# A transformer layer on one core: new operation orders and lags on four engines in the attention stage, one bias matmul, and one remainder in four on GpSimd

## The chip, the core and the metric

The kernel runs on one NeuronCore of a Trainium2 chip. The metric is the time of one execution on the device, in microseconds (us). The engines are TensorE (PE), VectorE (DVE), ScalarE (ACT), GpSimd (POOL) and SyncE (SP), which here issues transfers. Each engine executes its own queue of instructions in order and meets the others at semaphores: a wait at the head of a queue holds back everything behind it.

## The reference

Sixteen batches of 512 rows of 128 numbers go through an attention layer and a mixture of experts:

```python
x = x + _layernorm(attn(_layernorm(x)))
x = x + _layernorm(ffn(_layernorm(x)))
# attn, 16 heads of 8: k = softmax(k over the rows); kv = k^T v; out = silu(q) kv
#   out = (_layernorm(out) * g + b) * sigmoid(two small linear maps of x)
#   out = out @ w_out.T + b_out
# ffn: 8 experts of width 512, the best 2 per row, at most `capacity` rows per expert
#   routed = sum over chosen experts of weight * (silu(x rg) * (x ru)) rd
#   shared = silu(x sg) * (x su) @ sd      (width 1024, every row)
```

Each row must learn its place among the rows of its expert before it can be sent there.

## The kernel before, in words

The program has three stages; between them all engines meet. In the **attention stage** a batch of 512 rows lies as four tiles of 128 rows, and it goes through: the first layernorm and its turn to columns (`xn`, `xn_t`); keys, queries and gate (`k_in`, `q_in`, `g_in`); the maximum of the keys (`kmax`), a bias from it (`kbias`), the exponent (`exp`, whose turned form PE makes by `transposes(small_ps, ek_t)`); the product of keys and values (`kv`, `a_t`, `kvm`); the attended output and its norm (`on`, squares of `oy_ps`); its affine form times the gate (`u`); the projection with the bias `b_out` (`y_ps`), a norm, the residual (`res`) and one more norm (`xf`); its turned form (`xf_hi`, `xf_lo`); router logits, the two best experts (`top`), their one-hot form (`one_hot`, `mask`), ranks (PE) and places (`slot_now`); and last the scatter of the rows to their slots in DRAM, eight indirect transfers per batch that POOL issues, each one an instruction of POOL.

Every product of two full-precision tensors is done as three passes on halves: with a high part and a low part (the remainder), lo*hi + hi*lo + hi*hi. The high part is a copy by ACT (`high`), the remainder a subtraction by DVE or POOL (`low`). In this stage the **shared expert** of the batches is computed as well, as filler: a pair of steps takes one batch through eight chunks, four per step, each with `gate` and `up` (PE), `silu` (ACT), `hidden` (DVE, the product), `high` and `low`, and `down` (PE). Of the four remainders per step `low` runs on POOL for chunks 1 and 3 and on DVE for chunks 0 and 2 (semaphores `hlo_even` and `hlo_odd`). All inverse square roots are powers on POOL (`rs12` for x and the output row, `rs3` for y, `rs4` for the residual, `rs_o` for the attention's output), each after its variance on DVE (`ve12`, `ve3`, `ve4`, `ve_o`).

Each engine's queue is written as a function `step(h, i, q)`: with i the step, it attends batch i, projects batch i−1 and routes batch i−2; three lags, the same on every engine. Steps 0 to 3 and 14 to 17 are written out with constants, steps 4 to 13 are a hardware loop with two steps in its body:

```python
for i in range(4):
    step(i // 2, i, i % 2)
with fori(2, B // 2 - 1) as h:
    step(h, h * 2, 0)
    step(h, h * 2 + 1, 1)
for i in range(B - 2, B + 2):
    step(i // 2, i, i % 2)
```

The late steps have an order of their own (`late`, in which some operations come earlier). The loads are issued by SP: x of batch 0, the weights, x of batch 1 and 2, the shared expert's weights, then x of batch i+2 when the statistics of batch i−1 are done; in the middle of the stage it also clears buffers in DRAM. The shared expert's raw weights first land in `wide`, which is also the buffer of the attention's temporaries (`a_wide`); `low_shared` on POOL and `high_shared` on ACT split them.

The **expert stage** and the **final stage** follow. Their code is the same before and after.

## Time and profile before

| | |
|---|---|
| median of 3 runs | 731.84 us (731.38 to 732.8) |
| the profiled execution | 730.77 us, of which the span in the trace is 729.0 us |
| granted TensorE clock, mean | 0.959 of full speed |
| busy share: PE, DVE, ACT, POOL | 89%, 79%, 62%, 60% |
| first to third key maximum, steady steps, drain, later stages | 48.51, 265.16, 62.27, 353.06 us |

A busy share is a mean over the whole span. The stretches of the last line are cut at the starts of an instruction that comes once per batch, the maximum of the keys, which is the first work of DVE in a step. A step is the distance of two such starts.

### The profile page before, as it was taken

Reading aid. Unit: us, or ns where it says so; the run is one execution under the profiler, and the core shown is the slowest. Engines: PE = TensorE matmul, PEld = TensorE weight load, DVE = VectorE, ACT = ScalarE, POOL = GpSimd, SP = SyncE. Lnnn points to the kernel's source line nnn. Section 1 sums busy time; section 2 is a strip of 40 time slices with the busy share of each in tenths; the row PEclk is TensorE's granted clock in tenths of the full one; section 3 lists DMA queues with packets and bytes.
Section 4 is the critical chain, followed back from the end, with each engine's and each line's share of the span. In section 5 each row is a group of like instructions: output and inputs, shape, how many; then the busy total and the mean of one; then the engine's idle time right before and its main releaser. Section 6 shows DMA issues by size and latency. Waiting matters only on the chain. (4 is left out here: it accounts for less than half of the span.)

```text
span 729.0 us, 13632 instructions
## 1 busy us (share of the span) xinstructions
PE 648.1 (89%) x3284; PEld 492.3 (68%) x3284; DVE 576.3 (79%) x1920; ACT 454.1 (62%) x1111; POOL 434.1 (60%) x389
## 2 busy tenths in 40 slices
PE   4678999999999899997839999999999999999991
PEld 2345666666666566674628888888888778777770
DVE  5659998888889888877736787877776579999994
ACT  3556677776767576773426676666666566666661
POOL 3524788777777778777641576767667543333331
PEclk9769999999999999999878999999999999999995
DMA  7701222221211600000012233133310032222221
GB/s 231 309 9 47 67 74 74 73 69 69 69 54 37 212 8 8 8 8 5 4 38 73 89 110 90 62 105 101 101 51 33 33 107 104 95 93 86 86 86 44
DMA packets 29865, 55.12 MB, mean 76 GB/s; under 512 B 6370, under 2 KB 13522, under 8 KB 29826
## 3 DMA queue, kind: packets, MB, share of 16 engines
q1 hardware_dynamic: 23170, 44.11, 18.6%
q0 software_dynamic: 6656, 10.57, 4.1%
q8 instruction: 15, 0.25, 0.1%
q14 instruction: 24, 0.20, 0.1%
HBM read 26.16 MB, written 31.78 MB: 79 GB/s over the span
## 5 line engine op out<-in xcount | busy, mean ns | idle before, releaser
L368 POOL DMA_INDIRECT slot_x<-a_wide,a_slot_now x128 | 133.9, 1046 | 61.2 <-issue 37.0
L1129 POOL DMA_INDIRECT routed_y<-y_rows,dest x80 | 91.7, 1146 | 22.5 <-issue 17.9
L356 POOL TENSOR_TENSOR a_rs<-a_ve,mhalf 128x4 f32<-128x4 f32 (+1 forms) x52 | 67.3, 1295 | 38.2 <-DVE a_ve L774 22.3
L1493 DVE TENSOR_TENSOR hid<-gated,bank 128x512 f32<-128x512 f32 (+1 forms) x96 | 57.2, 596 | 40.5 <-PE bank L1681 30.4
L1309 ACT ACTIVATE gated<-bank 128x512 f32<-128x512 f32 (+1 forms) x96 | 50.6, 527 | 59.9 <-PE bank L1681 58.2
L1679 PE MATMUL bank<-xf_hi,xf_lo 128*128 128x512 f32 (+1 forms) x192 | 71.2, 371 | 1.4 <-DVE xf_lo L1484 1.4
L1453 POOL TENSOR_TENSOR h_lo<-hid,h_hi 128x512 fp32r<-128x512 f32 x24 | 34.2, 1425 | 63.4 <-ACT h_hi L1362 63.4
L1426 POOL TENSOR_TENSOR h_lo<-hid,h_hi 128x512 fp32r<-128x512 f32 (+1 forms) x32 | 32.6, 1018 | 63.4 <-ACT h_hi L1316 60.2
L1680 PE MATMUL bank<-xf_lo,xf_hi 128*128 128x512 f32 (+1 forms) x192 | 69.0, 359 | 0.0
L1681 PE MATMUL bank<-xf_hi 128*128 128x512 f32 (+1 forms) x192 | 68.9, 359 | 0.0
L1369 ACT ACTIVATE gated<-bank 128x512 f32<-128x512 f32 x64 | 37.9, 592 | 38.2 <-PE bank L1748 38.0
L918 PE MATMUL bank<-xf_hi,s_lo 128*128 (+1 forms) x128 | 55.3, 432 | 3.5 <-DVE a_wide L580 3.3
L1565 DVE TENSOR_TENSOR hid<-gated,bank 128x512 f32<-128x512 f32 x64 | 43.2, 681 | 16.8 <-POOL h_lo L1453 10.0
L1316 ACT ACTIVATE h_hi<-hid 128x512 fp32r<-128x512 f32 (+1 forms) x96 | 53.1, 553 | 4.8 <-DVE hid L1493 4.6
L1746 PE MATMUL bank<-xf_hi,s_lo 128*128 (+1 forms) x128 | 51.2, 400 | 0.0
L920 PE MATMUL bank<-xf_hi,s_hi 128*128 (+1 forms) x128 | 51.1, 399 | 0.0
L919 PE MATMUL bank<-xf_lo,s_hi 128*128 (+1 forms) x128 | 51.0, 399 | 0.0
L1748 PE MATMUL bank<-xf_hi,s_hi 128*128 (+1 forms) x128 | 50.7, 396 | 0.0
L1747 PE MATMUL bank<-xf_lo,s_hi 128*128 (+1 forms) x128 | 50.7, 396 | 0.0
L1362 ACT ACTIVATE h_hi<-hid 128x512 fp32r<-128x512 f32 x64 | 40.1, 626 | 12.7 <-DVE hid L1565 12.5
L580 DVE TENSOR_TENSOR a_wide<-a_wide,bank 128x512 f32<-128x512 f32 x64 | 43.8, 684 | 1.9 <-PE bank L920 1.3
L434 ACT ACTIVATE a_wide<-bank 128x512 f32<-128x512 f32 x64 | 38.1, 595 | 11.1 <-DVE a_wide L580 9.5
(212 smaller groups left out, 1956.7 us busy)
## 6 DMA issues: line engine op xcount, KB each, us to landing
routed_y<-shared SPq DMA_DIRECT2D x16, 512.0 KB
routed<-routed_y SPq DMA_DIRECT2D x16, 512.0 KB, 3.5
slot_x<-a_wide SPq DMA_DIRECT2D x10, 524.0 KB, 6.6
xg<-slot_x SPq DMA_DIRECT2D x16, 262.0 KB, 2.7
res<-x SPq DMA_DIRECT2D x16, 256.0 KB, 3.0
out<-fin SPq DMA_DIRECT2D x16, 256.0 KB, 2.0
slot_x<-a_wide,a_slot_now POOLq DMA_INDIRECT x128
raw<-rg SPq DMA_DIRECT2D x8, 256.0 KB, 2.8
```

Source lines behind the costliest of these rows:

```text
L356: g.tensor_tensor(dst[:, 0:width], src[:, 0:width], mhalf[:, 0:width], ALU.pow).then_inc(S[done], 1)
L368: g.indirect_dma_start(out=slot_x, out_offset=bass.IndirectOffsetOnAxis(ap=slot_now[q][:, c:c + 1], axis=0), in_=row_of(xf[q], c % J), in_ ...
L918: mm(dst, s_lo[:, wa:wa + P], a_hi, start=start, stop=False)
L919: mm(dst, s_hi[:, wa:wa + P], a_lo, start=False, stop=False)
L920: return mm(dst, s_hi[:, wa:wa + P], a_hi, start=False, stop=stop)
L1129: g.indirect_dma_start(out=routed_y, out_offset=bass.IndirectOffsetOnAxis(ap=dest[k][:, j:j + 1], axis=0), in_=y_rows[k % 2][:, j * H:(j + ...
L1316: nc.scalar.activation(h_hi[c % RING][:, 0:n], hid[c % 2][:, 0:n], ACT.Copy).then_inc(R["r_hhi"], 1)
L1493: v.tensor_tensor(hid[c % 2][:, 0:n], gated[c % 2][:, 0:n], up_ps[c % 2][:, 0:n], ALU.mult).then_inc(R["r_hid"], 1)
L1679: mm(dst, w_lo[q][:, wa:wa + P], a_hi, start=start, stop=False)
L1680: mm(dst, w_hi[q][:, wa:wa + P], a_lo, start=False, stop=False)
L1681: return mm(dst, w_hi[q][:, wa:wa + P], a_hi, start=False, stop=stop)
L1746: mm(dst, s_lo[:, wa:wa + P], a_hi, start=start, stop=False)
```

## The change

It only touches the attention stage. In place of three lags common to all engines, each operation is a small function and has a lag of its own on its engine: in step i PE computes the keys, the queries and the gate of batch i+1 and turns its exponent, ACT computes that exponent, DVE does the places of batch i−3, and so on. `turns` gives the tests (`live(lag)`: is batch i−lag one of the sixteen) and the chunk that belongs to a lag. Steps run from −3 to 19; −3 to 3 and 12 to 19 are written out, 4 to 11 are the loop. The steps that are written out have no separate order any more, but carry further waits (`ready`) for buffers whose readers are in other steps. Of four remainders per step one is on POOL (`POOL_LOWS`), three on DVE. The output bias is one matmul over 33 rows, in which rows 0 and 32 hold its high and low part and `pick` has ones in these rows and zeros in the others. The raw weights of the shared expert land in `shared`; squares go to a `scratch` of their own; `ve12` is split into `ve1` and `ve2`; seven small weights lie in the first buffer of the expert weights, and SP issues the load of those only when DVE's set-up is done.

The diff at its core (in the four new step functions what they replace is shown for POOL alone; indentation is cut):

```diff
--- before.py
+++ after.py
+POOL_LOWS = (3,)
+def ready(eng, name, count, most=B):
+    need(eng, S[name], min(count, most) if isinstance(count, int) else count)
+def low_ready(eng, m, c):
+    m, c = (m, c) if c >= 0 else (m - 1, c + CS)
+    own = [x for x in range(4) if (x in POOL_LOWS) == (c % 4 in POOL_LOWS)]
+    need(eng, S["hlo_p" if c % 4 in POOL_LOWS else "hlo_v"],
+         m * (2 * len(own)) + c // 4 * len(own) + own.index(c % 4) + 1)
 def steps(fori, step):
 
-    for i in range(4):
+    for i in range(-3, 4):
         step(i // 2, i, i % 2)
-    with fori(2, B // 2 - 1) as h:
+    with fori(2, (B - 4) // 2) as h:
         step(h, h * 2, 0)
         step(h, h * 2 + 1, 1)
-    for i in range(B - 2, B + 2):
+    for i in range(B - 4, B + 4):
         step(i // 2, i, i % 2)
 
-def stages(i):
-    if not isinstance(i, int):
-        return (True,) * 7
-    return i < B, 1 <= i <= B, i >= 2, i >= 2, i + 1 < B, i + 2 < B, i >= 3
+def turns(h, i, q):
+    static = isinstance(i, int)
+    live = lambda lag: not static or 0 <= i - lag < B
+    live_x = lambda lag: not static or 0 <= i - lag < B + 4
+    first = lambda lag: static and i == lag
+    last_of = lambda lag: (q - lag) % 2 == 1
+    chunk = lambda lag, c: (h + (q - lag) // 2, (q - lag) % 2 * 4 + c)
+    return live, live_x, first, last_of, chunk
...
-s_raw = wide[:, 0:3 * IS]
+s_raw = shared[:, 0:3 * IS]
+scratch = sb1("scratch", [P, N])
...
-        if isinstance(i, int) and i == 0:
+        live, live_x, first, last_of, chunk = turns(h, i, q)
+        if live(0):
+            power_out(i)
+        if live(2):
+            scatter(i - 2, (q - 2) % 2, (0, 1, 2))
+        if live_x(-2):
+            power_x(i + 2)
+        if live(2):
+            scatter(i - 2, (q - 2) % 2, (3, 4))
+            low(*chunk(2, 3))
+        if live(0):
+            power_y(i)
+        if live(2):
+            scatter(i - 2, (q - 2) % 2, (5,))
+        if first(-1):
             low_shared(0)
-        if isinstance(i, int) and i == 3:
-            g.wait_ge(S["filled"], 16 * FILLS)
-        if routed:
-            g.wait_ge(S["slot_now"], i - 2)
-            alone(g)
-            scatter(1 - q, range(0, 5))
-        if routed and not (isinstance(i, int) and i >= B):
-            low(h - 1 - (1 - q), 4 * (1 - q) + 3)
-        if project:
-            power(rs3, ve3, "ve3", "rs3", i - 1, J)
-        if routed:
-            scatter(1 - q, range(5, 8))
-        if project:
-            power(rs4, ve4, "ve4", "rs4", i - 1, J)
-        if share and not (isinstance(i, int) and i >= B):
-            low(h - 1, 4 * q + 1)
-        if attend:
-            power(rs_o, ve_o, "ve_o", "rs_o", i, J)
-        if ahead:
-            g.wait_ge(S["xn"], i + 2)
-        if not (isinstance(i, int) and i > B):
-            power(rs, ve, "ve12", "rs12", i + 2, 2 * J)
-        if isinstance(i, int) and i == 0:
+        if live(2):
+            scatter(i - 2, (q - 2) % 2, (6,))
+        if first(0):
+            low_shared(2)
+        if live(2):
+            scatter(i - 2, (q - 2) % 2, (7,))
+        if first(-1):
             low_shared(1)
-            low_shared(2)
+        if live(0):
+            power_res(i)
...
-            for part in (bo_lo, bo_hi):
-                mm(oy_ps[:, :], ones_r[:, :], part[:, :].rearrange("p (o h) -> p o h", o=1)
-                   .broadcast_to([1, J, H]), start=(part is bo_lo), stop=False, skip_group_check=True)
+        mm(oy_ps[:, :], pick[:, :], bo_parts[:, :].rearrange("p (o h) -> p o h", o=1)
+           .broadcast_to([LO + 1, J, H]), start=True, stop=False, skip_group_check=True)
...
--- in @block.scalar
+    def step(h, i, q):
+        live, live_x, first, last_of, chunk = turns(h, i, q)
...
+            high_shared(1)
+        if live(2):
+            high(*chunk(2, 0))
+            silu(*chunk(2, 2))
+        if live(-1):
+            turned_xn(i + 1)
+        if first(-1):
+            round_weights()
+        if live(0):
+            squares_of_out(i)
...
+            output_bias_high()
+        if live(4):
+            if last_of(4):
+                shared_in(h + (q - 4) // 2)
+        if live(3):
+            weight_tanh(i - 3)
+        if live(-1):
+            exponent(i + 1)
+        if live(2):
+            high(*chunk(2, 1))
+        if live(-1):
+            exp_in(i + 1)
+        if live(1):
+            features_high(i - 1)
+        if live(2):
+            silu(*chunk(2, 3))
+        if live(-1):
+            gate_tanh(i + 1, (q + 1) % 2)
+        if live(2):
+            high(*chunk(2, 2))
+        if live(0):
+            affine_out(i)
+        if live(1):
+            logits_turned(i - 1)
+        if live(2):
...
--- in @block.vector
+    def step(h, i, q):
+        live, live_x, first, last_of, chunk = turns(h, i, q)
+        if live(0):
+            key_max(i)
+        if live(3):
+            slots_of(i - 3, (q - 3) % 2)
+        if live(0):
+            key_bias(i)
+        if live(1):
+            variance_of_out(i - 1)
+        if live(2):
+            features(i - 2, h + (q - 2) // 2, (q - 2) % 2)
+            squared_scale(i - 2)
+        if live(-2):
+            moments_of_x(i + 2, (q + 2) % 2)
+        if live(3):
+            low(*chunk(3, 0))
+        if live(1):
+            normalise_out(i - 1)
+        if first(1):
+            output_bias_low()
+        if live(3):
+            variance_of_row(i - 3)
+            hidden(*chunk(3, 2))
+        if live(2):
+            features_low(i - 2)
+        if live(-3):
+            stats_of_x(i + 3, h + (q + 3) // 2, (q + 3) % 2)
+        if live(3):
+            low(*chunk(3, 1))
+        if live(4):
+            weights_of(i - 4)
+        if live(3):
+            distance(i - 3)
+        if live(0):
+            one_over_sum(i)
+            weighted_x_in(i)
+        if live(3):
+            hidden(*chunk(3, 3))
+            low(*chunk(3, 2))
+        if live(1):
+            gated_output(i - 1, (q - 1) % 2)
+        if live(2):
+            mean_square(i - 2)
+        if live(-1):
+            normalise_x(i + 1, (q + 1) % 2)
+        if first(-1):
+            gate_weights_in()
+        if live(2):
+            logits_in(i - 2)
+            top_of(i - 2)
+            hidden(*chunk(2, 0))
+            top_experts(i - 2)
+        if live(0):
+            kv_scaled(i)
+        if live(2):
+            experts_in_rows(i - 2, (q - 2) % 2)
+        if live(1):
+            variance_of_y(i - 1)
+        if live(0):
+            kv_in_heads(i)
+        if first(-1):
...
+        if live(2):
+            chosen_experts(i - 2)
+            hidden(*chunk(2, 1))
+        if live(1):
+            add_residual(i - 1)
+        if live(2):
+            places_of(i - 2)
+        if live(1):
+            stats_of_res(i - 1)
+        if live(2):
+            pick_places(i - 2)
+        if live(1):
+            moments_of_res(i - 1)
+        if live(-2):
+            variance_of_x(i + 2, (q + 2) % 2)
+        if live(1):
+            variance_of_res(i - 1)
+        if live(3):
+            logit_distance(i - 3)
...
--- in @block.tensor
+    def step(h, i, q):
+        live, live_x, first, last_of, chunk = turns(h, i, q)
+        if live(4):
+            down(*chunk(4, 3))
+        if live(3):
+            up(*chunk(3, 3))
+        if live(0):
+            weighted_x(i)
+        if live(1):
+            turn_output(i - 1)
+        if live(2):
+            logits(i - 2)
+            gate(*chunk(2, 0))
+            up(*chunk(2, 0))
+            logits_in_rows(i - 2)
+        if live(1):
+            projected(i - 1)
+        if live(0):
+            key_values(i)
+        if live(2):
+            gate(*chunk(2, 1))
+        if live(3):
+            down(*chunk(3, 0))
+        if live(2):
+            up(*chunk(2, 1))
+        if live(3):
+            down(*chunk(3, 1))
+        if live(2):
+            gate(*chunk(2, 2))
+            ranks(i - 2)
+        if live(-1):
             turn_xn(i + 1)
...
+        if first(-1):
+            gate_weights()
+        if live(4):
+            if last_of(4):
+                shared_rows(h + (q - 4) // 2, i)
+        if live(0):
+            attended(i)
+        if live(-1):
+            keys(i + 1)
+        if live(2):
+            up(*chunk(2, 2))
+            gate(*chunk(2, 3))
+        if live(3):
+            down(*chunk(3, 2))
+        if live(-1):
+            queries(i + 1)
+            turn_exp(i + 1, h + (q - 3) // 2)
+        if live(1):
+            turn_features(i - 1, (q - 1) % 2)
+        if live(-1):
+            gating(i + 1)
```

The order that results, at three places. Names in the rows are those of semaphores (in `waits`) and of buffers; `a_` marks this stage's buffers and `bank` is any PSUM bank.

ACT, around the exponent of the keys, in the loop's body. Before, at the start of the body:

```order
L474 ACT_TABLE_LOAD
L474 ACTIVATE a_ek_t,a_ksum<-bank,a_kbias 128x512 [waits kbias]
L478 ACTIVATE a_wide<-bank,a_lnb,a_lng 128x512 [waits onT_ps]
L422 ACTIVATE a_ek<-bank 128x512 [waits ekT_ps]
```

After, in the first half of the body:

```order
L459 ACTIVATE a_xn_t<-bank 128x512 [waits xnT_ps]
L463 ACTIVATE a_scratch,a_ssq_o<-bank 128x128 [waits out_ps]
L463 ACTIVATE a_scratch,a_ssq_o<-bank 128x128 x3
L70 REGISTER_ALU
L531 ACTIVATE a_tw<-a_dls 128x4 [waits dls]
L473 ACT_TABLE_LOAD [waits kbias]
L473 ACTIVATE a_ek_t,a_ksum<-bank,a_kbias 128x512 [waits k_in]
```

The exponent stood first in the step, with its table load ahead of the wait for `kbias`; now it stands behind the squares and the weight's tanh, and the load itself waits for `kbias`.

POOL, the second half of the loop's body, one step. Before:

```order
L368 DMA slot_x<-a_wide,a_slot_now 10240x131 [waits slot_now]
L368 DMA slot_x<-a_wide,a_slot_now 10240x131 x4
L360 REGISTER_ALU
L362 TENSOR_TENSOR a_h_lo<-a_wide,a_h_hi 128x512 [waits down,hhi]
L356 TENSOR_TENSOR a_rs<-a_ve,mhalf 128x4 [waits ve3]
L368 DMA slot_x<-a_wide,a_slot_now 10240x131 x3
L356 TENSOR_TENSOR a_rs<-a_ve,mhalf 128x4 [waits ve4]
L360 REGISTER_ALU
L362 TENSOR_TENSOR a_h_lo<-a_wide,a_h_hi 128x512 [waits down,hhi]
L356 TENSOR_TENSOR a_rs_o<-a_ve_o,mhalf 128x4 [waits ve_o]
L355 REGISTER_ALU [waits xn]
L356 TENSOR_TENSOR a_rs<-a_ve,mhalf 128x8 [waits ve12]
```

After:

```order
L389 TENSOR_TENSOR a_rs_o<-a_ve_o,mhalf 128x4 [waits ve_o]
L413 DMA slot_x<-a_wide,a_slot_now 10240x131 [waits slot_now]
L413 DMA slot_x<-a_wide,a_slot_now 10240x131 x2
L70 REGISTER_ALU [waits ve2]
L398 TENSOR_TENSOR a_rs<-a_ve,mhalf 128x8 [waits ve1]
L413 DMA slot_x<-a_wide,a_slot_now 10240x131 x2
L401 REGISTER_ALU
L403 TENSOR_TENSOR a_h_lo<-a_wide,a_h_hi 128x512 [waits down,hhi]
L376 TENSOR_TENSOR a_rs<-a_ve,mhalf 128x4 [waits ve3]
L413 DMA slot_x<-a_wide,a_slot_now 10240x131 x3
L383 TENSOR_TENSOR a_rs<-a_ve,mhalf 128x4 [waits ve4]
```

The scatters (L368 before, L413 after) stood in groups of five and three; in the loop they now stand in groups of three, two and three, with the power for x and the output row (L398), and the remainder and the power for y, between. One of two remainders is gone, and the power for the attention's output (L389) is first.

PE, from the attended output to the turn of the exponent. Before, these operations are apart; the stretch of the body with the exponent's turn (L909 with `a_ek_t`) and the bias (L1031) reads:

```order
L918 MATMUL bank<-xf_hi,s_lo 128x512 [waits hid]
L919 MATMUL bank<-xf_lo,s_hi 128x512
L920 MATMUL bank<-xf_hi,s_hi 128x512
L909 MATMUL bank<-ident,a_ek_t 128x128 [waits kvn,exp]
L909 MATMUL bank<-ident,a_ek_t 128x128 x3
L1027 MATMUL bank<-a_xn_t,a_wg 128x512
L1031 MATMUL bank<-a_bo_lo,a_ones_r 128x512 [waits u]
L1031 MATMUL bank<-a_bo_hi,a_ones_r 128x512
L1034 MATMUL bank<-a_wo_c,a_wide 128x128 x4
L1041 MATMUL bank<-a_ek,a_xn 128x128 [waits ek]
L1041 MATMUL bank<-a_ek,a_xn 128x128 x3
```

After, the turn of the next batch (L1096 with `a_xn`), the attended output (L1223), the keys (L1162) and the queries (L1168) of the next batch and the turn of its exponent stand close together:

```order
L1096 MATMUL bank<-ident,a_xn 128x128 [waits xn]
L1096 MATMUL bank<-ident,a_xn 128x128 x3
L1223 MATMUL bank<-a_kvm,a_q_t 128x128 [waits res,silu_q,kvm]
L1223 MATMUL bank<-a_kvm,a_q_t 128x128 x3
L1162 MATMUL bank<-a_xn_t,a_wqkv 128x512 [waits xnT,place]
L1100 MATMUL bank<-xf_hi,s_lo 128x512 [waits hid]
L1101 MATMUL bank<-xf_lo,s_hi 128x512
L1102 MATMUL bank<-xf_hi,s_hi 128x512
```

and, one chunk's product later:

```order
L1100 MATMUL bank<-a_h_hi,s_lo 128x512 [waits hlo_v]
L1101 MATMUL bank<-a_h_lo,s_hi 128x512
L1102 MATMUL bank<-a_h_hi,s_hi 128x512
L1168 MATMUL bank<-a_xn_t,a_wqkv 128x512
L1096 MATMUL bank<-ident,a_ek_t 128x128 [waits yr,exp]
L1096 MATMUL bank<-ident,a_ek_t 128x128 x3
L1259 MATMUL bank<-ident,a_wide 128x128 [waits xf]
L1259 MATMUL bank<-ident,a_wide 128x128 x3
```

The turn of the exponent waited at the start of the step for the exponent of the same step's keys; it is now at the end of the step in which the keys are made, behind two chunks' products and a third, and the turn of `xf` (L1259) follows it.

## Rows read from the trace of the kernel before

**Rows 1.** The trace by windows: span, busy time of each engine, clock, DMA share, GB/s.
```profile
core 0: us, PE busy (x) PEld busy (x) DVE busy (x) ACT busy (x) POOL busy (x), PEclk, DMA share, GB/s
0.00:48.51 48.51, 27.11 (x93) 16.75 (x94) 29.20 (x107) 21.56 (x51) 20.55 (x29) 0.79 0.57 205
48.51:313.67 265.16, 244.60 (x1330) 171.56 (x1329) 233.98 (x1067) 185.49 (x479) 194.72 (x173) 0.99 0.19 60
313.67:375.94 62.27, 47.23 (x230) 32.58 (x230) 41.14 (x181) 28.19 (x71) 46.22 (x42) 0.92 0.03 6
375.94:729.00 353.06, 329.13 (x1632) 271.40 (x1632) 271.99 (x567) 218.86 (x512) 172.61 (x145) 0.96 0.25 82
190.50:210.71 20.21, 18.83 (x101) 13.04 (x101) 18.18 (x85) 14.46 (x37) 15.70 (x14) 1.00 0.21 65
```

**Rows 2.** Timeline of DVE, two of the sixteen key maxima: start, duration (us), instruction.
```profile
210.71 0.68 DVE L713 TENSOR_REDUCE a_kmax<-bank 128x1 f32<-128x512 f32 x1
...
313.67 0.68 DVE L713 TENSOR_REDUCE a_kmax<-bank 128x1 f32<-128x512 f32 x1
```

**Rows 3.** Timeline of DVE, a loop step; brackets: idle before, and who ended it.
```profile
193.01 0.69 DVE L728 SCALAR_TENSOR_TENSOR a_wide<-a_tg,a_wide 128x512 f32<-128x512 f32 x1 [0.85 <-ACT a_wide L478]
...
196.73 0.29 DVE L753 COPY a_a_t<-bank 128x128 f32<-128x128 f32 x1 [0.91 <-PE bank L1041]
```

**Rows 4.** Timeline of PE, the end of that step and the next.
```profile
206.79 0.19 PE L969 MATMUL bank<-a_takenb,a_onesb 128*128 128x32 bf16 x1 [1.02 <-DVE a_mask L670]
...
212.05 0.39 PE L918 MATMUL bank<-xf_hi,s_lo 128*128 x1
212.28 0.39 PE L919 MATMUL bank<-xf_lo,s_hi 128*128 x1
...
214.14 0.49 PE L1031 MATMUL bank<-a_bo_lo,a_ones_r 1*128 1x512 f32 x1
214.47 0.39 PE L1031 MATMUL bank<-a_bo_hi,a_ones_r 1*128 1x512 f32 x1
```

**Rows 5.** Timeline of ACT, the end of that step.
```profile
208.78 0.60 ACT L422 ACTIVATE xf_hi<-bank 128x512 f32 x1 [2.92 <-PE bank L914]
209.40 1.28 ACT L474 ACT_TABLE_LOAD   x1
211.74 0.69 ACT L474 ACTIVATE a_ek_t<-bank,a_kbias 128x512 f32<-128x512 f32 x1 [1.05 <-DVE a_kbias L715]
```

**Rows 6.** Timeline of DVE, the one-hot pair in that step and in the drain.
```profile
205.21 1.31 DVE L663 TENSOR_TENSOR a_oh<-a_expert_id,a_wide 128x32 bf16<-128x32 f32 x2
...
357.98 0.29 DVE L663 TENSOR_TENSOR a_oh<-a_expert_id,a_wide 128x32 bf16<-128x32 f32 x2
```

**Rows 7.** Timeline of POOL, the same step.
```profile
205.10 1.26 POOL L362 TENSOR_TENSOR a_h_lo<-a_wide,a_h_hi 128x512 fp32r<-128x512 f32 x1
...
207.65 1.70 POOL L356 TENSOR_TENSOR a_rs<-a_ve,mhalf 128x8 f32<-128x8 f32 x1
...
212.43 0.97 POOL L368 DMA_INDIRECT slot_x<-a_wide,a_slot_now  x1 [0.30 <-issue]
```

**Rows 8.** Timelines of SP's queue, DVE and PE in the start.
```profile
6.22 0.91 SPq L285 DMA_DIRECT2D res<-x  x2
...
7.56 1.12 DVE L609 TENSOR_SCALAR a_xn<-res,a_mv,a_rs 128x128 f32<-128x128 f32 x4 [1.85 <-POOL a_rs L356]
...
28.93 2.72 DVE L728 SCALAR_TENSOR_TENSOR a_wide<-a_tg,a_wide 128x512 f32<-128x512 f32 x1 [2.42 <-POOL s_lo L376]
...
45.66 1.11 PE L914 MATMUL bank<-ident,a_wide 128*128 128x128 f32 x4 [2.54 <-DVE a_wide L863]
```

**Rows 9.** The page, DMA issues: KB each, median us from issue to landing.
```profile
res<-x SPq DMA_DIRECT2D x16, 256.0 KB, 3.0
```

**Rows 10.** Timelines of POOL and DVE in the drain.
```profile
335.63 1.27 POOL L368 DMA_INDIRECT slot_x<-a_wide,a_slot_now  x1 [0.30 <-issue]
...
360.07 0.20 DVE L631 TENSOR_SCALAR a_slot_now<-a_slotf 128x8 uint32<-128x8 f32 x1
...
372.61 1.70 POOL L356 TENSOR_TENSOR a_rs<-a_ve,mhalf 128x8 f32<-128x8 f32 x1
```

1120 lines of the change are left out of this document (583 added, 537 removed).

## Prediction

> **What bounds the kernel now.** I read the stretches first [rows 1]. The attention stage is 375.9 of 729.0 us: 48.5 us until the third batch's key maximum (`a_kmax`, one per batch), 265.2 us for thirteen more steps, 62.3 us of drain. The expert and shared stages after it (353.1 us) have the same code before and after, line for line, so the change can only move the first three. In the steady part the last row of [rows 1], which ends at a start of `a_kmax` [rows 2], is one step, 20.21 us. In it PE is busy 18.83, DVE 18.18, POOL 15.70, ACT 14.46. No engine fills the step: PE and DVE wait for each other in turn. DVE stands 0.85 us before `u` for the affine result of ACT and 0.91 us before `a_a_t` for PE [rows 3]; PE stands 1.02 us before the ranks for the mask of DVE [rows 4]. The reader is to see that these are order waits: each engine is idle while it has other work, queued behind the waiting instruction. A further loss shows in durations, not as a wait: the two one-hot comparisons take 1.31 us for the pair in the steady part and 0.29 in the drain [rows 6]. The long pair begins at 205.21 and lasts until 206.5, when the remainder (`a_h_lo`) that POOL began at 205.10 ends [rows 7]. In the drain POOL only scatters at that time.
>
> The Trainium skill, "SBUF — State Buffer", section "Who interferes with whom", says that a Vector instruction with two SBUF inputs contends with a GpSimd instruction that reads SBUF, and the later one blocks until the first is done. The trace agrees in these rows.
>
> **The steady step, engine by engine.** *DVE*: of four remainders per step DVE does two now and three afterwards. One is 0.69 us long and, back to back, some 0.6 us of the engine's time (estimate from starts in the same stretch): +0.6. The POOL remainder that covered the one-hot pair goes; the one that stays stands in the new order between two groups of scatters and the power for y. By my count of the queue it falls beside `max_index`, which has one input: −1.02 us, the excess of the pair. Work per step: 18.18 + 0.6 − 1.0 = 17.8 us. *PE*: one bias pass of two goes, at the pitch of 0.33 us between the two [rows 4], so 18.83 − 0.33 = 18.5. Matmul ends are modelled, so that is an upper value; counted by the starts of the same step, PE has about 17.7 us of passes. *POOL*: 15.70 − 1.26 = 14.4 busy, plus eight gaps of 0.30 between scatters [rows 7], 16.8. It must then stand about 1 us for `ve3`, whose power stands ahead of three scatters and of the power for `rs4`: 17.8. *ACT*: two table loads as before, 14.5.
>
> **The loop through the engines.** In the new order `attended` (which waits for `res`) and the keys of the next batch stand together on PE, and DVE's next step starts with that batch's key maximum. So the loop is: maximum 0.7, slots 0.2 (now between maximum and bias), bias 0.3, then ACT. Before, the table load of 1.28 us (start 209.40) ran while ACT waited anyway, and the exponent followed the bias with a wait of 1.05 us [rows 5]. The order shows the load behind the wait for `kbias` now, so 1.28 and the exponent's 0.69 are both on the loop: what was covered is exposed. Then PE, from the turn of the exponent to the end of the next keys: everything but three products and the queries. A product is three passes of 0.23 (pitch of [rows 4]), the queries two of some 0.43, together 3.0 us, so 18.5 − 3.0 = 15.5 by busy time, 14.7 by starts. With some 0.3 us for hand-overs: 0.7 + 0.2 + 0.3 + 1.28 + 0.69 + 0.3 + 14.7 to 15.5 = 18.2 to 19.0. Four limits lie between 17.8 and 19.0, so little slack is left for any of them. I take 18.5 us, the upper PE figure and the middle of the loop. For its bounds: 17.8, if all fits, and 19.8, if POOL's remainder still collides with a long DVE operation.
>
> Here a rule speaks against the change. The Trainium skill, "ScalarE: Activation LUTs", section "What ACT_TABLE_LOAD costs", puts a drain of about 1.38 us beside the load of 1.28. By it the loop would be 19.6 to 20.4 and the gain nearly gone. The row shows the load starting 0.02 us after the activation ahead of it and no idle time for a drain, so the measurement decides: 1.28.
>
> Steady part: 13 x 18.5 = 240.5 us. The thirteen steps now take 265.2 where 13 x 20.21 is 262.7, so 2.4 us come from a burst of clearing transfers in the middle that stays. 242.9 us against 265.2: **−22.3**.
>
> **The start.** Later: the variance of batch 0 now stands behind the statistics of batch 1, whose load SP issues only from 6.2 us on [rows 8]. With about 3 us to landing (the profile's median for `res`, [rows 9]), 0.8 of statistics and 1.7 of power, `a_xn` of batch 0 starts near 12 instead of 7.56: +4.5 on the first maximum. Two weight splits of POOL stand ahead of the power for the first output. Earlier: `u` of batch 0 waits 2.42 us for such a split and then takes 2.72 instead of 0.69 beside the next; the weights no longer share its buffer, so the wait falls away. PE's wait of 2.54 us for `xf` stands ahead of the keys of batch 2 [rows 8], and afterwards behind them. −2.4 − 2.0 − 2.5 + 4.5 gives −2.4, and I take −2, with ±4, since the granted clock here is 0.79 as a mean [rows 1] and PE may be cold longer.
>
> **The drain.** Last maximum to the next stage takes 62.3 us. The last batch's slots come 46.4 us after the last maximum (360.07 in [rows 10] against 313.67 in [rows 2]). Later POOL is the bound: eight scatters per batch at 1.27, ended by the last power, at 374.3 [rows 10]. New: slots of batch 14 after one step of 18.5 and a thin one of about 15, at +33.7; POOL then needs 8 x 1.29 + 1.70 + 1.26 = 13.3 per batch, twice: +60.3, and some 1.6 to 3.3 until the last writes have landed and all engines meet: about 62.3, so **0**, ±2. The ordering of the drain was written out apart before; it now follows the steady order, two steps longer, but its last steps hold only shared work, beside the scatters.
>
> **Static steps.** Of the thirteen, five are now written out instead of looped, with up to seven waits ahead of an instruction. No row shows a wait long satisfied as idle time, so nothing is charged; if each step lost 0.5 us to them, it would be +2.5.
>
> **Sum.** 729.0 − 22.3 − 2 + 0 = 704.7 us of span; the profiled execution took 730.77, 1.8 above its span: 706.5. The median of the runs is 731.84, 1.1 above that execution: 707.5. I say **707**.
>
> **Rivals.**
> - *All fits* (0.12): step 17.8, the starts' count for PE, start −4: 707 − 9 − 2 = 696. For it: every busy time allows it. Against: four limits within 1 us.
> - *Collision stays* (0.20): POOL's remainder meets `u`, `kvh` or the one-hot pair, all with two SBUF inputs. POOL's place drifts with its scatters. Step 19.5 to 19.8: 720 to 724.
> - *POOL becomes the bound, slower than before* (0.09). Each wait for `ve3` and `ve4` has three scatters behind or ahead of it, and `xf` opens DVE's step behind the power for `rs4`. In the drain a scatter takes 1.27 + 0.30 = 1.57 [rows 10]. POOL's step is 8s + 6.1 of powers and remainder + 1 of wait; it exceeds 20.2 from s = 1.64. At s = 1.7 the step is 20.7, +6 us in thirteen, and 3 in the drain: about 740. For it: that long one. Against: in the steady part one takes 0.97 + 0.30 = 1.27 [rows 7].
> - *No change* (0.03): the waits only change places, as PE's 1.02 for the mask could go to `attended` behind `res`, and the exposed table load with 0.5 more closes the loop at 20.2: 731.
> - *Rest* (0.06): steady step as forecast, but start or drain 6 us or more longer, 713 to 719.
>
> The forecast (step 18.1 to 19.0, 702 to 714) has 0.50. The range 698 to 722 holds it, the rest, over half of the collisions and part of "all fits", 0.80 in all. About 0.2% is what a measurement of this kernel tells from no change; faster has 0.88, same 0.03, slower 0.09.
>
> **What would show it.** The distance of the starts of the key maximum, 18.5 us, shows the middle term. The ACT table load should begin after the bias of the maximum, with an idle time ahead of it. The one-hot pair should take about 0.3, and the remainders be 0.69 on DVE, three a step. PE should no longer wait for the mask; what is left should be a wait for `res` ahead of `attended` or for the exponent ahead of its turn. The prediction is wrong if one-hot stays at 1.3 us, if `xf` waits on POOL's power, or if the first maximum of batch 2 comes after 50 us.

## The result: 723.2 us, a third of the forecast gain

The changed kernel takes 723.21 us (median of 4 runs, 722.25 to 725.0) where the kernel before takes 731.61 (4 runs, 728.93 to 732.8): a ratio of 0.9893, 95% interval 0.9859 to 0.9927. It is faster by 8 us, where 24 were forecast, and lies above the stated range of 698 to 722. The profiled execution took 725.0 us, its span is 723.3. It was the slowest of its four, so a difference between two profiled executions and a difference between two medians can be some 4 us apart.

First the trace by windows, cut as in [rows 1]: at the third and the last start of the key maximum and at the first load of the expert stage. The last row is one step of the loop.

```profile
core 0: us, PE busy (x) PEld busy (x) DVE busy (x) ACT busy (x) POOL busy (x), PEclk, DMA share, GB/s
0.00:51.21 51.21, 25.11 (x88) 16.16 (x89) 28.48 (x106) 19.92 (x49) 17.97 (x27) 0.90 0.54 194
51.21:302.97 251.76, 234.61 (x1294) 170.32 (x1293) 232.24 (x1065) 185.79 (x471) 176.32 (x159) 0.99 0.19 64
302.97:370.14 67.17, 51.23 (x256) 36.30 (x254) 45.49 (x198) 32.46 (x81) 52.74 (x48) 0.91 0.03 5
370.14:723.30 353.16, 327.93 (x1632) 270.33 (x1632) 272.87 (x567) 218.81 (x512) 171.36 (x145) 0.97 0.25 82
186.30:205.91 19.61, 18.86 (x106) 13.83 (x105) 18.35 (x85) 14.76 (x41) 14.57 (x14) 1.00 0.20 67
```

| stretch | before [rows 1] | forecast | after |
|---|---|---|---|
| to the third key maximum | 48.51 | 46.5 | 51.21 |
| thirteen steps | 265.16 | 242.9 | 251.76 |
| drain | 62.27 | 62.3 | 67.17 |
| later stages | 353.06 | 353.1 | 353.16 |

All three terms missed, by 4.7, 8.9 and 4.9 us. So about half of the miss lies in the steps and half in the start and the drain. VectorE's busy time in the step did not fall from 18.18 to 17.8, it rose to 18.35. The reason is visible in one group. VectorE's timeline of that step, and GpSimd's beside it:

```profile
194.83 0.69 DVE L994 TENSOR_TENSOR a_h_lo<-a_wide,a_h_hi 128x512 fp32r<-128x512 f32 x1
195.43 0.69 DVE L794 SCALAR_TENSOR_TENSOR a_wide<-a_tg,a_wide 128x512 f32<-128x512 f32 x1
196.10 2.76 DVE L719 TENSOR_SCALAR a_xn<-res,a_mv,a_rs 128x128 f32 x4
201.22 0.31 DVE L920 TENSOR_TENSOR a_oh<-a_expert_id,a_wide 128x32 bf16<-128x32 f32 x2
205.91 0.69 DVE L729 TENSOR_REDUCE a_kmax<-bank 128x1 f32<-128x512 f32 x1 [0.27 <-PE bank L1162]
```

```profile
195.65 1.31 POOL L413 DMA_INDIRECT slot_x<-a_wide,a_slot_now  x1 [0.30 <-issue]
196.96 1.29 POOL L403 TENSOR_TENSOR a_h_lo<-a_wide,a_h_hi 128x512 fp32r<-128x512 f32 x1
201.19 1.04 POOL L376 TENSOR_TENSOR a_rs<-a_ve,mhalf 128x4 f32<-128x4 f32 x1 [2.93 <-DVE a_ve L801]
```

The one-hot pair has gone from 1.31 to 0.31, as forecast. But the four instructions that normalise x (`a_xn`, 1.12 us in [rows 8]) now take 2.76: GpSimd's remainder begins when the third of them ends, and the fourth is over only 0.6 us after it. The views of one line show that a single instruction is hit (durations in ns, minimum, median and maximum), before and after:

```profile
L609 DVE TENSOR_SCALAR a_xn<-res,a_mv,a_rs x64: 336/341/346, 7.6 to 302.8; 128x128 f32 x40, 128x128 f32<-128x128 f32 x24
```

```profile
L719 DVE TENSOR_SCALAR a_xn<-res,a_mv,a_rs x64: 333/340/1997, 12.1 to 295.6; 128x128 f32<-128x128 f32 x32, 128x128 f32 x32
```

ScalarE and PE of the same step show the second suspect, the table load:

```profile
187.58 1.28 ACT L473 ACT_TABLE_LOAD   x1 [0.90 <-DVE a_kbias L735]
```

```profile
189.71 0.66 PE L1096 MATMUL bank<-ident,a_ek_t 128*128 128x128 f32 x4 [0.48 <-ACT a_ek_t L473]
```

The load stands idle for 0.90 us until the bias is there, as forecast, and PE then waits 0.48 for the exponent. ScalarE's exponent starts at 188.87, 0.01 us behind the end of the load, and the other load of the step (191.55 to 192.83) has no more than 0.02 us idle on either side. So a load cost its 1.28 us and nothing beside it, and the longer loop of 19.6 us that the prediction weighed is not what made this step 19.6. So three explanations compete for the step of 19.5 us: the collision on VectorE, the exposed load, and PE itself, which shows only some 0.7 us of idle time in the step.

Of the signs that the prediction named, the short one-hot pair, the idle time ahead of the table load and PE's wait for the exponent came. The step of 18.5 us did not, and one of its three signs of being wrong did come: the third key maximum lies at 51.21, after 50.

### The profile page after: what moved, and what is told of

It reads as the page before. It is cut to its first block and busy times, and to the rows that moved or that the text cites. A ratio compares the mean times of both kernels' runs of the same rounds, so it can differ in the third digit from the quotient of the medians.

```text
span 723.3 us, 14043 instructions
## 1 busy us (share of the span) xinstructions
PE 638.9 (88%) x3268; PEld 493.1 (68%) x3268; DVE 579.1 (80%) x1933; ACT 457.0 (63%) x1111; POOL 418.4 (58%) x378
## 5 line engine op out<-in xcount | busy, mean ns | idle before, releaser
L413 POOL DMA_INDIRECT slot_x<-a_wide,a_slot_now x128 | 132.2, 1033 | 34.4 <-issue 33.5
L1752 DVE TENSOR_TENSOR hid<-gated,bank 128x512 f32<-128x512 f32 (+1 forms) x96 | 57.2, 596 | 39.5 <-PE bank L1940 29.6
L1100 PE MATMUL bank<-xf_hi,s_lo 128*128 (+1 forms) x128 | 59.4, 464 | 4.1 <-DVE a_wide L989 3.9
L463 ACT ACTIVATE a_scratch<-bank 128x128 f32<-128x128 f32 x128 | 33.6, 278 | 39.0 <-PE bank L1247 22.7
L2005 PE MATMUL bank<-xf_hi,s_lo 128*128 (+1 forms) x128 | 51.4, 402 | 0.2 <-DVE hid L1824 0.2
L1621 ACT ACTIVATE h_hi<-hid 128x512 fp32r<-128x512 f32 x64 | 40.0, 626 | 13.8 <-DVE hid L1824 13.6
L376 POOL TENSOR_TENSOR a_rs<-a_ve,mhalf 128x4 f32<-128x4 f32 x16 | 16.7, 1044 | 55.1 <-DVE a_ve L801 55.1
```

The costliest lines, as they stand in the source:

```text
L413: g.indirect_dma_start(out=slot_x, out_offset=bass.IndirectOffsetOnAxis(ap=slot_now[q][:, c:c + 1], axis=0), in_=row_of(xf[q], c % J), in_ ...
L1100: mm(dst, s_lo[:, wa:wa + P], a_hi, start=start, stop=False)
L1752: v.tensor_tensor(hid[c % 2][:, 0:n], gated[c % 2][:, 0:n], up_ps[c % 2][:, 0:n], ALU.mult).then_inc(R["r_hid"], 1)
L2005: mm(dst, s_lo[:, wa:wa + P], a_hi, start=start, stop=False)
```

## The experiments

Fourteen kernels. Times are medians; "steps" is the stretch of thirteen steps in that kernel's own profiled execution (251.76 in the changed kernel).

**All four remainders on VectorE.**

```diff
-            POOL_LOWS = (3,)
+            POOL_LOWS = ()
...
-                        low(*chunk(2, 3))
...
                         normalise_x(i + 1, (q + 1) % 2)
+                    if live(3):
+                        low(*chunk(3, 3))
```

> The changed kernel with all four remainders on VectorE (the one for chunk 3 behind the normalised x), none on GpSimd. In the changed kernel the four instructions that write a_xn take 2.76 us in every steady step, where they took 1.12 before, and they overlap GpSimd's remainder (196.96 to 198.25 against 196.10 to 198.86). Theory 'collision': DVE loses 1.64 and gains 0.6 of work, so a_xn is back at 1.1 and the step falls from 19.5 to about 18.5 (PE and the exponent's loop take over): 13 steps x 1.0 = -13 us; in the drain GpSimd loses four remainders of 1.3, -3 to -5 us; in sum 706 to 709. Rival 'PE is full': PE shows only 0.74 us of idle time in the step, so no more than that can be won: step 18.9 to 19.4, in sum 712 to 721, and DVE then waits for PE.

Measured: 712.87 us (5 runs), ratio to before 0.9743 (0.9723 to 0.9763). The windows of the thirteen steps and of one:

```profile
49.88:288.04 238.16, 228.93 (x1294) 170.00 (x1294) 218.96 (x1078) 184.54 (x471) 161.00 (x147) 1.00 0.20 67
158.61:176.95 18.34, 17.85 (x101) 13.32 (x100) 17.23 (x85) 14.50 (x39) 12.73 (x12) 1.00 0.22 72
```

`a_xn` is back at 1.11 us. VectorE has one remainder more and is busy 17.2 instead of 18.35. The steps alternate between 18.3 and 18.66, 18.5 as a mean, which is the step of the forecast. PE is busy 96% of the stretch. "PE is full" could not have given more than 0.7 us a step; 1.0 came. The total of 712.87 lies above the 706 to 709 of the theory and inside the rival's 712 to 721: the step decides for the collision, the total does not. The drain gave 0.8 of the 3 to 5 expected. The medians differ by 10.3 us and the profiled spans by 14.0, since this kernel's profile is of its fastest execution. Of the 13.6 in thirteen steps, 1.6 is in the first (16.43 against 18.02), in which nothing collides in either kernel; the other twelve, in which `a_xn` had been hit, gave 12.0.

**The remainder later on GpSimd, behind the power for y.**

```diff
                         scatter(i - 2, (q - 2) % 2, (3, 4))
-                        low(*chunk(2, 3))
                     if live(0):
                         power_y(i)
+                    if live(2):
+                        low(*chunk(2, 3))
```

> The changed kernel with GpSimd's remainder moved behind the power for y, where GpSimd now stands idle 2.9 us before. It would then run at about 202.4 to 203.7 of the step shown, beside VectorE's add of the residual (one operand in PSUM), its reductions and its small products. Theory 'collision': a_xn back at 1.1, nothing else long enough to lose more than 0.3, step about 18.3 to 18.7, in sum 708 to 713. Rival 'the lock only moves': the residual's add (1.12) or the rest grows by 1 us or more and the step stays at 19.2 to 19.6: 720 to 724. Rival 'PE is full': a_xn at 1.1 and the step still 19.0 to 19.4: 716 to 721.

Measured: 732.67 us (12 runs), ratio 1.0021: all the gain gone. None of the three theories had this. The timelines of VectorE and of GpSimd in a step:

```profile
160.13 0.69 DVE L990 TENSOR_TENSOR a_wide<-a_wide,bank 128x512 f32<-128x512 f32 x1 [1.72 <-POOL a_h_lo L403]
```

```profile
157.78 1.04 POOL L376 TENSOR_TENSOR a_rs<-a_ve,mhalf 128x4 f32<-128x4 f32 x1 [2.84 <-DVE a_ve L802]
158.81 1.28 POOL L403 TENSOR_TENSOR a_h_lo<-a_wide,a_h_hi 128x512 fp32r<-128x512 f32 x1
```

`a_xn` takes 1.11 everywhere, so the collision is gone; but the remainder frees a buffer that VectorE's next product (`hidden`) writes, and VectorE now stands 1.72 us for it. The step is 19.8. An order wait of 1.7 replaced a collision of 1.6. That accounts for a part of the loss only: in its profile (729.77 us, the fastest of twelve) the thirteen steps are 2.6 us longer than in the changed kernel and the drain 3.3 (70.43), while the median is 9.5 us longer. The rest stays open. That GpSimd had 2.9 us of idle time there said nothing of the deadline.

**The bias matmul twice, on the changed kernel and on `e1_all_dve`.**

```diff
-                    mm(oy_ps[:, :], pick[:, :], ...
+                    for _ in range(2):
+                        mm(oy_ps[:, :], pick[:, :], ...
```

> The changed kernel with the bias matmul done twice (the second one overwrites the first), as many bias passes as before the change. If PE sets the step, each of sixteen steps grows by the pass of 0.33 to 0.42: +5 to +6 us, 728 to 729. If VectorE with its collision sets it ('collision'), the pass disappears in PE's idle 0.74 us: +0 to +1.5 us.

> On top of e1_all_dve: the bias matmul twice, as in e3_two_bias, where it cost 1.1 us in sum. With VectorE's collision gone PE is busy 97% of a step. Theory 'PE sets the step once the collision is gone': a pass of 0.33 us in each of 16 steps comes out in full: +4.5 to +6 us, 717.5 to 719. Rival 'the loops set it, not the sum of passes': +0 to +2.

Measured: 724.31 us on the changed kernel, +1.1, with 250.24 us for the thirteen steps, none longer by more than 0.03 us than before the edit. On `e1_all_dve` 715.16, +2.3, with 240.96 for the thirteen steps: +2.8, 0.22 a step. PE's busy time there rose by 2.87 (231.80 against 228.93). So a pass costs 0.22 us and not 0.33, and it comes out in full once the collision is gone, not at all before. My expected 4.5 to 6 had the right theory and the wrong price: the pitch between the two bias passes in [rows 4] was not that of this pass in a full queue. The pass here has 33 rows and those of [rows 4] one; what a pass of one row costs in a full queue no run shows.

**The exponent's table load early**, by an exponent of one column ahead of the wait, on `e1_all_dve` and on the changed kernel.

```diff
+            hot = sb1("hot", [P, 1])
...
                 def exponent(b):
+                    if not (isinstance(b, int) and b == 0):
+                        nc.scalar.activation(hot[:, :], lnb[:, 0:1], ACT.Exp)
                     ready(act, "k_in", b + 1)
```

> On top of e1_all_dve: a one-column exponent stands ahead of the wait for the key bias, so that the table load of 1.28 us begins when ScalarE is free and not when kbias is there; in e1_all_dve it waits 0.41 us. It is the term of the prediction's loop through the exponent. If that loop sets the step (PE idle 0.49 us at the turn of the exponent): -0.2 to -0.4 us in each of 15 steps, -3 to -6 in sum. If PE's passes set it, which are busy 97% there: the wait goes but PE has no more than that 0.49 to give: -0 to -3.

> The changed kernel as it is (one remainder in four on GpSimd, colliding with a_xn) with only the one-column exponent ahead of the wait for the key bias, which took e1_all_dve from 712.9 to 704.0 (2.6 us of it before the third key maximum, 3.7 in thirteen steps). Theory 'VectorE with its collision sets the step, ScalarE's table load does not': steady steps stay at 19.3 to 19.6, the start gains 2 to 3: 720 to 722. Rival 'the loop through the exponent sets the step': each step 0.3 to 0.5 shorter, 715 to 717.

Measured: 703.97 us on `e1_all_dve` (-8.9; ratio 0.9624), 712.17 on the changed kernel (-11.0; ratio 0.9723, 0.9706 to 0.974). In the first, ScalarE's timeline shows the load ahead of the bias, which is ready at 173.3:

```profile
172.51 1.28 ACT L469 ACT_TABLE_LOAD   x1
173.92 0.67 ACT L475 ACTIVATE a_ek_t<-bank,a_kbias 128x512 f32<-128x512 f32 x1
```

Its steps alternate between 18.06 and 18.5 (234.46 in sum, -3.7), its third key maximum comes 2.6 earlier and PE is busy 97.5%. Both totals lie below what any of the theories gave (-3 to -6, and 715 to 717). In the second I had expected the thirteen steps to keep their length, and they lost 10.3. They hold an experiment of their own. The starts of `a_xn` and of the key maximum on VectorE, and of GpSimd's remainder, in three successive steps (the second to the fourth that have both):

```profile
90.23 1.11 DVE L722 TENSOR_SCALAR a_xn<-res,a_mv,a_rs 128x128 f32 x4
99.01 0.69 DVE L732 TENSOR_REDUCE a_kmax<-bank 128x1 f32<-128x512 f32 x1
108.35 1.11 DVE L722 TENSOR_SCALAR a_xn<-res,a_mv,a_rs 128x128 f32 x4
117.35 0.69 DVE L732 TENSOR_REDUCE a_kmax<-bank 128x1 f32<-128x512 f32 x1 [0.28 <-PE bank L1165]
126.87 2.76 DVE L722 TENSOR_SCALAR a_xn<-res,a_mv,a_rs 128x128 f32 x4
```

```profile
91.94 1.29 POOL L404 TENSOR_TENSOR a_h_lo<-a_wide,a_h_hi 128x512 fp32r<-128x512 f32 x1
110.06 1.30 POOL L404 TENSOR_TENSOR a_h_lo<-a_wide,a_h_hi 128x512 fp32r<-128x512 f32 x1
127.73 1.29 POOL L404 TENSOR_TENSOR a_h_lo<-a_wide,a_h_hi 128x512 fp32r<-128x512 f32 x1
```

Three times, two of them shown, the remainder starts 1.7 us behind `a_xn`, when its four instructions are done, and both are short; from 126.87 on it starts 0.86 to 0.95 behind, nine times, and `a_xn` takes 2.5 to 2.8. The steps (from one key maximum to the next) are 17.7 to 18.3 while they miss each other and 18.9 to 19.4 afterwards. The kernel and GpSimd's load are the same in all of them, so the collision alone is worth about 1 us a step. That these three steps are early ones is not the reason: in `e7_table`, where nothing collides, the same three are 17.77, 18.25 and 18.47 and the later ones 18.06 to 18.52. Of the 10.3 us, 7.2 came in the first four steps, of which the last three have escaped the collision. The last nine, with it, are 19.13 as a mean and not 19.47: the load is worth 0.3 there, and 0.25 in the twelve steps behind the first in `e7_table`.

**The start: the variance of batch 0 early.**

```diff
                         moments_of_x(i + 2, (q + 2) % 2)
+                    if first(-2):
+                        variance_of_x(0, 0)
...
-                    if live(-2):
+                    if live(-2) and not first(-2):
                         variance_of_x(i + 2, (q + 2) % 2)
```

> The changed kernel with the variance of batch 0 put directly behind its moments, ahead of the statistics of batch 1, whose rows only land at 9.3 us. The first power then starts at about 5.7 instead of 10.43, the first a_xn at 7.5 instead of 12.12. Theory 'the start is lost at that wait': the first key maximum comes 4.5 us earlier if centring sd (2.4 us of VectorE, from 16.20) moves with it, and about 2 if not; the third one and the end come 2 to 5 us earlier: 718 to 721. Rival: the start is bound by the weights (the third maximum at 51.21 waits for PE, which waits for the queries' SiLU): under 1 us.

Measured: 724.09 us, +0.9, nothing. `a_xn` of batch 0 moved only from 12.12 to 11.64, since it stands itself behind the statistics, and the first key maximum stayed at 18.77 behind the centring of sd.

**The start, second attempt, on `e1_all_dve`.**

```diff
+                    if first(-2):
+                        variance_of_x(0, 0)
+                        normalise_x(0, 0)
...
                         one_over_sum(i)
+                    if first(0):
+                        centre_sd()
+                        output_weights()
...
```

The three calls are moved here from their old places.

> On top of e1_all_dve: batch 0 is normalised ahead of the statistics of batch 1, and centring sd and the output weights (2.4 and 4.9 us, the latter stretched by GpSimd's splits of the weights at 27.2 to 31.9) are put into VectorE's wait of 3.4 us in step 0. In e4_var_first the power alone came early and a_xn of batch 0 still stood behind the statistics of batches 1 and 2 (11.64 us). Theory 'VectorE's order sets the start': first a_xn at about 7.5, first key maximum at 13 to 14 instead of 18.2, second at 26 to 28 instead of 31.6, third at 46 to 47.5 instead of 49.9, in sum -2 to -4. Rival 'the weights' arrival and PE at its lower clock set it': the third maximum moves by less than 1 us.

Measured: 711.23 us, -1.6, within the runs' spread. The first key maximum came at 12.88, the second at 32.03: what I had put into VectorE's wait stretched over it (centring from 18.71, output weights to 26.0, beside GpSimd's splits) and `a_a_t` came late; PE stood 8.78 us for it. The third came at 50.80, 0.9 later than in `e1_all_dve` (49.88). By that sign the rival came out, but the edit made a new wait of its own, so it tests neither.

**The start, third attempt, on `e7_table`.** Batch 0 first, centring at the end of step 0, the splits later (the variance and the normalisation of batch 0 as in the attempt before):

```diff
                     if live_x(-2):
                         power_x(i + 2)
+                    if first(0):
+                        low_shared(0)
+                        low_shared(1)
...
                     if first(0):
+                        centre_sd()
                         output_weights()
```

> All remainders on VectorE and the exponent's table loaded early (e7_table: 704.0), and a start in which batch 0 is normalised ahead of the statistics of batch 1, centring sd stands at the end of step 0 instead of ahead of the first key maximum (in e6_start it stood ahead of a_a_t, which then kept PE idle 8.8 us), and GpSimd's first two splits of the weights stand in step 0 behind the power for x. Theory 'VectorE's order sets the start': maxima at 13, 26 and 43 to 45 instead of 19.2, 31.2 and 47.3: 700 to 702. Rival 'PE's lower clock or the arrival of the weights': the third maximum at 46 to 48, 703 to 705.

Measured: 700.08 us (5 runs), ratio to before 0.956 (0.9543 to 0.9577). The key maxima come at 12.88, 24.20 and 43.79, against 19.19, 31.17 and 47.29 in `e7_table`, as the theory said. Three moves were made at once; which of them gave how much is not shown. VectorE's timeline, first of the changed kernel, then of this one:

```profile
17.45 1.22 DVE L661 SCALAR_TENSOR_TENSOR shared<-a_sd_sum,shared 128x1024 f32<-128x1024 f32 x1
18.66 0.68 DVE L729 TENSOR_REDUCE a_kmax<-bank 128x1 f32<-128x512 f32 x1
27.20 2.46 DVE L671 SCALAR_TENSOR_TENSOR a_wo_c<-a_wo_sum,raw 128x128 f32<-128x128 f32 x1
29.58 2.42 DVE L673 SCALAR_TENSOR_TENSOR raw<-a_bo_sum,raw 33x128 f32<-33x128 f32 x1
```

```profile
12.88 0.69 DVE L730 TENSOR_REDUCE a_kmax<-bank 128x1 f32<-128x512 f32 x1 [0.68 <-PE bank L1167]
23.63 0.29 DVE L672 SCALAR_TENSOR_TENSOR a_wo_c<-a_wo_sum,raw 128x128 f32<-128x128 f32 x1
23.84 0.27 DVE L674 SCALAR_TENSOR_TENSOR raw<-a_bo_sum,raw 33x128 f32<-33x128 f32 x1
```

The output weights took 4.9 us beside GpSimd's splits and take 0.56 alone.

**The drain, on `e1_all_dve`:** the last power behind the last scatter.

```diff
-                    if live_x(-2):
+                    if live_x(-2) and not (isinstance(i, int) and i == B + 1):
                         power_x(i + 2)
...
                         scatter(i - 2, (q - 2) % 2, (7,))
+                    if isinstance(i, int) and i == B + 1:
+                        power_x(i + 2)
```

> On top of the kernel with all remainders on VectorE (e1_all_dve: 712.9 us, drain 66.4 us from the last key maximum to the next stage's first load): the power that gives the last batch's row weights goes behind the last scatter instead of between its third and fourth. Theory 'GpSimd bounds the end of the drain with the work that stands ahead of the last scatter': the power of 1.7 to 2.0 us leaves the path and runs while the last writes land (3.0 us), so the drain is 64.5 to 64.9, in sum 711. Rival: VectorE's places of the last batch bound it: no change.

Measured: 711.61 us, -1.3, but a drain of 67.64 instead of 66.4. The last scatter ended 25.9 us behind the places of batch 14 instead of 28.2; ScalarE's timeline shows where that went:

```profile
353.46 0.20 ACT L532 ACTIVATE a_tw<-a_dls 128x4 f32<-128x4 f32 x1 [9.09 <-DVE a_dls L974]
353.57 0.58 ACT L460 ACTIVATE a_y_t<-bank 128x512 f32<-128x512 f32 x1
355.35 0.60 ACT L460 ACTIVATE shared<-bank 128x512 f32<-128x512 f32 x1 [1.20 <-PE bank L1099]
```

The tanh waited 9.1 us for the moved power, and the last shared rows stood behind it.

**The drain once more**, with that tanh behind the shared rows, on `e1_all_dve` and on the fastest kernel (both with the edit of `e5_drain`):

```diff
-                    if live(3):
+                    if live(3) and not (isinstance(i, int) and i == B + 2):
                         weight_tanh(i - 3)
+                    if isinstance(i, int) and i == B + 3:
+                        weight_tanh(B - 1)
```

> e5_drain once more, with ScalarE's tanh of the last batch's weights behind its copy of the last shared rows. In e5_drain the eight scatters ended 2.3 us sooner after the places of batch 14 than in e1_all_dve (25.9 against 28.2 us), but the tanh then waited 9.1 us for the power that had been moved, the copy of the shared rows stood behind it, and the next stage began 4.6 us after the last scatter instead of 3.0. Theory 'the drain is GpSimd's work ahead of the last scatter, and e5 lost its gain in ScalarE's queue': drain 64.5 to 65.5 instead of 66.4 (e1) and 67.6 (e5), in sum 710.5 to 711.5. Rival 'the drain is set elsewhere': 66.4 to 67.6, 712 to 713.

> The kernel of the run best (700.1 us, drain 66.5) with the same two moves in the drain. By the first theory 1.5 to 2 us less: 698 to 699. By the rival 700 to 701.

Measured: 710.19 us (ratio 0.9706, 0.9686 to 0.9727) with a drain of 66.52, and 698.60 (ratio 0.956, 0.954 to 0.9579) with a drain of 64.82 against 66.54. The drain of the second came out as the first theory said; its gain of 1.5 us in the total is not clear of noise, since both kernels have the same ratio to before, 0.956. In the first the drain did not shorten, though its total lies below even the first theory's. There the places of batch 14 themselves came 1.5 us later after the last maximum than in `e1_all_dve` (36.6 against 35.1 us), and VectorE's centring of the next stage's weights, behind the last row weights, now ends last (at 355.65, and the next stage's first load starts at 355.92). In both the next stage begins 4.0 us after the last scatter instead of 3.0. The drain is settled in part only.

**Two parts of the change alone, on the kernel before.**

```diff
-                        for part in (bo_lo, bo_hi):
+                        for part in (bo_hi,):
...
-                               .broadcast_to([1, J, H]), start=(part is bo_lo), stop=False, skip_group_check=True)
+                               .broadcast_to([1, J, H]), start=True, stop=False, skip_group_check=True)
```

> The kernel before with one of its two bias matmuls (the one of the low part is left out, so the bias is rounded): this part of the change alone, one pass of PE less. If the sum of PE's passes sets its step: -0.33 us in 16 steps, -5 us, 726 to 727. If the waits between the engines set it (PE stands 1.02 us for the mask, VectorE for ScalarE and PE): 0 to -1.5 us, 730 to 732.

Measured: 730.67 us (12 runs), ratio 0.9977 (0.9964 to 0.9989), about -1.4 us, with thirteen steps of 264.96 against 265.16: waits set the step there, and a pass less is lost in them.

```diff
-                    if late:
+                    if share:
                         low(m, c + 1)
...
-                    if share and not (isinstance(i, int) and i >= B):
-                        low(h - 1, 4 * q + 1)
```

> The kernel before with the remainders of chunks 1 and 5 moved from GpSimd to VectorE (ahead of the product that needs their buffer), in the old order: this part of the change alone. The remainder that ran beside the one-hot pair (1.31 us instead of 0.29) is GpSimd's other one, so I look at which product, one-hot or custom operation, returns to its short form. By the prediction's term, +0.6 of work and -1.0 of collision on VectorE: -0.2 to -0.4 us in each of 14 steps, 726 to 729. If waits set the step and the short form does not return: 0 to +6 (VectorE 0.6 longer), 731 to 738.

Measured: 727.80 us (6 runs), ratio 0.9938 (0.9921 to 0.9956), -4.2 us; the thirteen steps took 260.83, -4.3. The one-hot pair is short. The line's view of before and of this kernel:

```profile
L663 DVE TENSOR_TENSOR a_oh<-a_expert_id,a_wide x32: 176/188/1270, 64.3 to 358.1; 128x32 bf16<-128x32 f32 x32
```

```profile
L661 DVE TENSOR_TENSOR a_oh<-a_expert_id,a_wide x32: 179/190/211, 64.9 to 352.7; 128x32 bf16<-128x32 f32 x32
```

This is the forecast's trade of +0.6 for -1.0 us on VectorE, and it paid about what it said: in one step (190.00 to 209.80) VectorE is busy 17.71 us where it was 18.18 [rows 1].

Added up, these two parts give 5.6 us. What the new orders and lags are worth alone no run shows.

## Why the prediction was wrong

**The step that failed** is the place of GpSimd's one remaining remainder: "By my count of the queue it falls beside `max_index`, which has one input". It fell beside `a_xn`, 3 us earlier. The second half of that sentence failed with it: I had looked for collisions only among operations with two inputs in SBUF, and so named `u`, `kvh` and the one-hot pair in the rival. `a_xn` has one input and two columns of scalars. The trace of before gave no warning. GpSimd's remainder ended 0.4 us ahead of `a_xn` there, and what did run beside it, in every steady step, was a power of four columns, which made neither longer:

```profile
198.82 1.11 DVE L609 TENSOR_SCALAR a_xn<-res,a_mv,a_rs 128x128 f32 x4
```

```profile
198.73 1.07 POOL L356 TENSOR_TENSOR a_rs<-a_ve,mhalf 128x4 f32<-128x4 f32 x1 [0.33 <-DVE a_ve L774]
```

The collision cost 1.64 us of VectorE and 1.0 us of the step: 12.0 us in twelve steps, and the thirteen differ by 13.6 between the changed kernel and `e1_all_dve`. A part of the forecast was too dear in return: `e1_all_dve` took 238.16 where I had 242.9. Of these 4.7, 2.4 are the burst that I kept and that did not come back (no step of the changed kernel is over 19.7), and 2.1 the first of the thirteen steps, which is 16.43 and not 18.5. The difference of 13.6 and 4.7 is the miss of 8.9. The rival "collision stays", 19.5 to 19.8 and 720 to 724, describes the result; I gave it 0.20. That rival named other victims, and its total fits in part by luck: the thirteen steps took 19.37 us each as a mean, less than its 19.5 to 19.8, and the start and the drain, which it left as forecast, took 9.6 more.

The Trainium skill, "SBUF — State Buffer", section "Who interferes with whom", says of `tensor_scalar` that it can enter a mode in which it takes both pairs of ports and then contends with GpSimd, next to the rule on two inputs that I cited. The trace agrees as to the remainder: 2.76 us beside it, 1.11 without. Beside the power of four columns it shows no contention, and that `a_xn` was in this mode no run shows.

**The loop through the engines is supported.** Without the collision the step is 18.5 us. Two of the loop's terms were changed by themselves and both showed: covering the exposed table load gave 0.25 us a step there and 0.3 beside the collision, and one pass of PE more cost 0.22. Beyond the forecast, the third maximum came 2.6 and 3.2 us earlier in the two runs of the table edit. Only one such load of 1.28 us stands exposed between the first and the third maximum (at 33.05 in the changed kernel), and five kernels with the same start code have that maximum between 48.69 and 51.25, so what the load costs in the start stays open.

**PE** was mis-sized in the other direction: a bias pass is worth 0.22 us, not 0.33, and nothing in the steps before the collision goes.

**The start** (-2 forecast, +2.7 measured). The profiles of five kernels with the same code up to the third maximum have it at 48.69, 49.88, 50.46, 51.21 (the changed kernel) and 51.25, so the change is +0.2 to +2.7, and none reached the forecast. `a_xn` of batch 0 began at 12.12, as forecast. Two terms were missing: centring sd stands ahead of the first key maximum, which came 5.8 us later instead of 4.5, and the collision of `u` with GpSimd's splits did not vanish but moved to the output weights, 4.9 us ahead of the second maximum. The fastest start removes both, and its order brought 3.5 us (43.79 and 43.87 in two kernels against 47.29), which is more than that spread.

**The drain** (0 forecast, +4.9 measured). The places of batch 14 came at +34.5 us (33.7 forecast). Behind them GpSimd's last scatter ended 29.6 us later, where I had 26.6, and the next stage began 3.0 after that, where I had 2.0. The 16 scatters, two powers (3.4) and two remainders (2.6) took the 26.6 that I had counted. What I had put at nothing lies around the first scatter, on GpSimd:

```profile
337.77 1.05 POOL L383 TENSOR_TENSOR a_rs<-a_ve,mhalf 128x4 f32<-128x4 f32 x1
339.01 1.03 POOL L413 DMA_INDIRECT slot_x<-a_wide,a_slot_now  x1 [0.19 <-issue]
341.90 0.99 POOL L413 DMA_INDIRECT slot_x<-a_wide,a_slot_now  x1 [1.85 <-issue]
```

The scatter starts 1.5 us behind the places (337.51), behind the power for the residual, and an idle time of 1.85 us instead of 0.30 follows it, whose cause stays open. The experiments took work out of the rest: 1.4 us for the remainders (`e1_all_dve`, from the places of batch 14 on) and 2.3 for a power (`e5_drain`), of which the drain kept 1.7 in `best2` and nothing in `d1_drain`.

**Each wait long satisfied cost nothing**, as assumed: the static steps among the thirteen take 18.0 to 19.6 us and those of the loop 19.4 to 19.7.

## What to carry to other kernels

When work is moved between GpSimd and VectorE, list for each new place every VectorE operation that reads and writes SBUF, those with one input too, within the drift of GpSimd's queue, and price the longest as a collision; an estimate of where it falls is worth little when four limits lie within one microsecond. When a step has several limits that close together, the worth of a term depends on what else is left: here a pass of PE cost nothing in the steps beside the collision and 0.22 us a step without it. A thing moved into an idle time needs its deadline checked, not the idle time: three edits here (`e2_later`, `e5_drain`, `e6_start`) traded one wait for another.
